# Softmax row sums spread by three bf16 matmuls instead of one fp32 matmul, with the fill-in projections and the key transposes placed anew

## The edit

The sum accm (fp32) is split into three bf16 terms: ACT copies it to bf16 (a_hi), the DVE subtracts that in place, ACT copies the rest (a_mid), and the DVE subtracts that into the bf16 buffer ctxn (the third term). The spread is then three accumulating bf16 matmuls for each half, with ones in bf16, instead of one fp32 matmul for each half. a_hi and a_mid lie in the memory of recip. The spread and the reciprocal move from tile 12 to tile 18, the normalisation from group 5 to group 7, the first rotation from group 2 to group 3. The table FILL is new: more projection matmuls at tiles 1 to 3, 8, 13, 19 and 20, none at 5, 6, 18 and at every third tile from 22 to 58; it still holds 64 in a head. In the last head the 40 matmuls that are left end at tile 29. The key transposes lie at groups 1, 9 and 14 of one head and at group 4 of the next. After the last head the spread stands before the seventh output block instead of the fifth, and the threshold spread at tile 61 instead of 58.

```diff
--- before.py
+++ after.py
@@ -23,16 +23,20 @@
 EPS = 1e-5
 ISQ = 1.0 / math.sqrt(128.0)
 
-T_DEN = 12
+T_DEN = 18
 RING = 12
 NPIECE = 5
 
 
 FILL = [1] * 64
-for _t, _n in ((2, 3), (3, 3), (5, 0), (6, 0), (12, 0), (13, 4), (24, 0), (34, 0), (44, 0), (54, 0)):
+for _t in (5, 6, 18, *range(22, 60, 3)):
+    FILL[_t] = 0
+for _t, _n in ((1, 2), (2, 3), (3, 4), (8, 3), (13, 3), (19, 6), (20, 2)):
     FILL[_t] = _n
 FILL_FIRST = [0] * 8 + [1] * 8 + [2] * 32 + [1] * 16
-FILL_LAST = FILL[:38] + [0] * 26
+FILL_LAST = [n if sum(FILL[:t + 1]) <= 40 else 0 for t, n in enumerate(FILL)]
 
 CTX = {0: [(1, 62)], 1: [(1, 63)], 2: [], 3: [], 4: [(0, 0)], 5: [(0, 1), (0, 2)], 6: [(0, 3), (0, 4)]}
 for _t in range(7, 64):
@@ -87,6 +91,7 @@
     s_sc, s_ex, s_cx, s_ev = sem("s_sc"), sem("s_ex"), sem("s_cx"), sem("s_ev")
     s_pr, s_ac, s_ln, s_nm = sem("s_pr"), sem("s_ac"), sem("s_ln"), sem("s_nm")
     s_sp = [sem(f"s_sp{i}") for i in range(2)]
+    s_hi, s_r1, s_lo = sem("s_hi"), sem("s_r1"), sem("s_lo")
     s_gt, s_gv, s_um, s_cl = sem("s_gt"), sem("s_gv"), sem("s_um"), sem("s_cl")
     s_w = [sem(f"s_w{i}") for i in range(NPIECE)]
     s_pw, s_po = sem("s_pw"), sem("s_po")
@@ -99,7 +104,7 @@
 
     idf = sb("idf_s", [128, 128], F32)
     idb = sb("idb_s", [128, 128], BF16)
-    ones_sq = sb("ones_sq", [128, 128], F32)
+    ones_sq = sb("ones_sq", [128, 128], BF16)
     sel = sb("sel_s", [8, 512], BF16)
     iota_s = sb("iota_s", [64, 1], F32)
     gbc = sb("gbc", [4, 1], F32)
@@ -160,6 +165,10 @@
     bias = [sbo(f"bias{i}", [128, 512], F32) for i in range(2)]
     ostk.close()
 
+    a_hi = recip[:, 0:512].bitcast(BF16)
+    a_mid = recip[:, 512:1024].bitcast(BF16)
     pieces = [wq_t[1][:, :], wq_t[0][:, :], V[:, 0:4096], KT[:, 0:4096], V[:, 4096:8192]]
     outst = [KT[:, 4096 + i * 1024: 4096 + (i + 1) * 1024].bitcast(F32) for i in range(4)]
 
@@ -257,11 +266,17 @@
 
         def spread_sums(j):
             i = DEN[j]
-            t.wait_ge(s_ac, 16 * j + 16)
-            t.matmul(p_sc[i % 2][:, 0:512], ones_sq[:, :], accm[:, 0:512],
-                     start=True, stop=True)._wait_ge(s_ex, i - 1)
-            t.matmul(p_sc[i % 2][:, 512:1024], ones_sq[:, :], accm[:, 512:1024],
-                     start=True, stop=True).then_inc(s_sc, 1)
+            t.wait_ge(s_lo, j + 1)
+            t.wait_ge(s_ex, i - 1)
+            for half in range(2):
+                a, b = half * 512, (half + 1) * 512
+                t.matmul(p_sc[i % 2][:, a:b], ones_sq[:, :], a_hi[:, a:b],
+                         start=True, stop=False)
+                t.matmul(p_sc[i % 2][:, a:b], ones_sq[:, :], a_mid[:, a:b],
+                         start=False, stop=False)
+                mm = t.matmul(p_sc[i % 2][:, a:b], ones_sq[:, :], ctxn[j % 2][:, a:b],
+                              start=False, stop=True)
+            mm.then_inc(s_sc, 1)
 
         def gate_transposes():
             t.wait_ge(s_um, 2)
@@ -307,7 +322,7 @@
                     gate_transposes()
                 if j == 31 and tt == 50:
                     threshold_transpose()
-                if j == 31 and tt == 58:
+                if j == 31 and tt == 61:
                     threshold_spread()
         context(31, 62)
         context(31, 63)
@@ -331,9 +346,9 @@
                     elif pos == 2:
                         t.wait_ge(s_ev, 64)
                     elif pos == 4:
-                        spread_sums(31)
                         t.wait_ge(s_um, 6)
                     elif pos == 6:
+                        spread_sums(31)
                         t.wait_ge(s_ex, DEN[31] + 1)
                 if pc == 4:
                     t.matmul(p_out[pos], u_m[:, pos * 128:(pos + 1) * 128],
@@ -384,10 +399,16 @@
             i = DEN[j]
             p = p_sc[i % 2][:, :]
             s.activation(p, p, AF.Ln)._wait_ge(s_sc, i + 1).then_inc(s_ln, 1)
+            s.activation(recip[:, :], p, AF.Exp, scale=-1.0
+                         )._wait_ge(s_ln, j + 1).then_inc(s_ex, 1)
+        def split_hi(j):
             if j >= 1:
                 s.wait_ge(s_nm, j)
-            s.activation(recip[:, :], p, AF.Exp, scale=-1.0
-                         )._wait_ge(s_ln, j + 1).then_inc(s_ex, 1)
+            s.copy(a_hi, accm[:, :])._wait_ge(s_ac, 16 * j + 16).then_inc(s_hi, 1)
+        def split_mid(j):
+            s.copy(a_mid, accm[:, :])._wait_ge(s_r1, j + 1).then_inc(s_hi, 1)
 
         for c in range(2):
             for half in range(2):
@@ -407,9 +428,15 @@
                              scale=ISQ)._wait_ge(s_sc, i + 1).then_inc(s_ex, 1)
                 if tt == 1 and j > 0:
                     take_context(j - 1)
+                if tt == 7 and j > 0:
+                    split_hi(j - 1)
+                if tt == 12 and j > 0:
+                    split_mid(j - 1)
                 if tt == T_DEN and j > 0:
                     reciprocal_sums(j - 1)
         take_context(31)
+        split_hi(31)
+        split_mid(31)
         reciprocal_sums(31)
 
     def vector_program(v):
@@ -507,10 +534,17 @@
             v.tensor_add(acc[:, :], acc[:, :], pair[g % 3][:, :]
                          )._wait_ge(s_pr, 8 + 16 * j + g + 1).then_inc(s_ac, 1)
 
+        def split_r1(j):
+            v.tensor_sub(accm[:, :], accm[:, :], a_hi)._wait_ge(s_hi, 2 * j + 1).then_inc(s_r1, 1)
+        def split_lo(j):
+            if j >= 2:
+                v.wait_ge(s_sp[j % 2], 16 * (j // 2))
+            v.tensor_sub(ctxn[j % 2][:, :], accm[:, :], a_mid
+                         )._wait_ge(s_hi, 2 * j + 2).then_inc(s_lo, 1)
         def normalise(j):
             v.wait_ge(s_ex, DEN[j] + 1)
-            if j >= 2:
-                v.wait_ge(s_sp[j % 2], 16 * (j // 2))
             v.tensor_mul(ctxn[j % 2][:, :], raw[:, :], recip[:, :]
                          )._wait_ge(s_ev, 2 * j + 2).then_inc(s_nm, 1)
 
@@ -537,24 +571,32 @@
                                  )._wait_ge(s_ex, TILE[j, 4 * g + 3] + 1).then_inc(s_pr, 1)
                 if g > 1:
                     accumulate(j, g - 1)
+                if g == 1 and j > 0:
+                    split_r1(j - 1)
+                if g == 2 and j > 0:
+                    split_lo(j - 1)
                 if j == 0 and g in (3, 6):
                     transpose_k(0, 2 if g == 3 else 3)
-                if j % 4 == 3 and j < 31 and g in (1, 6, 10, 14):
-                    transpose_k(j // 4 + 1, g // 4)
-                if g == 5 and j > 0:
+                if j % 4 == 3 and j < 31 and g in (1, 9, 14):
+                    transpose_k(j // 4 + 1, (1, 9, 14).index(g))
+                if j % 4 == 0 and j > 0 and g == 4:
+                    transpose_k(j // 4, 3)
+                if g == 7 and j > 0:
                     normalise(j - 1)
                 if j < 31:
-                    if g == (2 if j > 0 else 9):
+                    if g == (3 if j > 0 else 9):
                         rotate(j + 1, 0)
                     if g == 11:
                         rotate(j + 1, 1)
-                elif g == 2:
+                elif g == 3:
                     take_gates(0)
             accumulate(j, 15)
             v.wait_ge(s_ac, 16 * j + 15)
             if j > 0:
-                v.wait_ge(s_sc, DEN[j - 1] + 1)
+                v.wait_ge(s_lo, j)
             v.tensor_add(accm[:, :], acc[:, 0:R], acc[:, R:2 * R]).then_inc(s_ac, 1)
+        split_r1(31)
+        split_lo(31)
         normalise(31)
 
         for k in range(64):
@@ -689,10 +731,12 @@
             if new:
                 sy.wait_ge(s_sc, TILE[j, 15] + 1)
                 place_k(h + 1, 0)
+            if j % 4 == 0 and j > 0:
+                place_k(h, 3)
             if j > 0:
                 spill(j - 1)
             if new:
-                for c in range(1, 4):
+                for c in range(1, 3):
                     sy.wait_ge(s_sc, TILE[j, 16 * c + 15] + 1)
                     place_k(h + 1, c)
 
```

## What the kernel has to compute

```python
xn = _layernorm(x)                                   # (2, 4096, 4096)
q = rope((xn @ Wq) split into 32 heads of 128)
blocks = kv_cache[block_table]                       # 512 blocks of 16 keys: 8192 keys, 8 KV heads
K, V = blocks[:, 0], blocks[:, 1]                    # each shared by 4 query heads
scores = einsum('bhsd,bhtd->bhst', q, K) / sqrt(128)
attn = softmax(scores, axis=-1)
ctx = einsum('bhst,bhtd->bhsd', attn, V)
out = x + ctx @ Wo + (xn @ W.T + b) + lora_of_selected_rank(xn)
```

## The kernel as it stood

| what | value |
|---|---|
| time, median of 3 runs | 3316.47 us (3315.58 to 3318.19) |
| the profiled execution's own time, and span of its slowest core | 3317.19 us, 3315.6 us |
| spans of all cores | 3312.5 to 3315.6 us |
| PE busy | 3240.7 us (98%) |
| ACT busy | 2213.8 us (67%) |
| DVE busy | 2131.5 us (64%) |
| chain that ended last | PE 92%, ACT 5%, DVE 1%, issue 1% |
| in 240 to 2300 us, PE / ACT / DVE busy | 2041.6 / 1934.7 / 1781.1 us of 2060 |
| in 2410 to 3316 us, PE / ACT / DVE busy | 902.5 / 0.1 / 86.2 us of 906 |

### One profiled run, no edit

The page is one execution under the profiler, slowest core; times in us unless marked ns, Lnnn a source line. Parts: engine busy times, 40 slices in busy tenths (PEclk is TensorE's granted clock), DMA queues, the critical chain, the costliest instruction groups (busy, mean ns, idle before and its releaser), DMA issues.

```text
span 3315.6 us, 36833 instructions; the slowest of 8 cores (3312.5 to 3315.6 us)
## 1 busy us (share of the span) xinstructions
PE 3240.7 (98%) x14897; PEld 1457.5 (44%) x14897; DVE 2131.5 (64%) x1588; ACT 2213.8 (67%) x2229; POOL 172.2 (5%) x173
## 2 busy tenths in 40 slices
PE   4999999999999999999999999999999999999999
PEld 3444444444444444444444444444344444444444
DVE  6688888888888888888888888888801100110111
ACT  6799999999999999999999999999700000000000
POOL 0000100100010010001001000100000000000000
PEclk9999999999999999999999999999999999999999
DMA  9500511330142133014203302400376646655662
GB/s 257 87 17 17 80 32 29 52 57 17 20 79 35 23 54 55 17 33 67 42 17 55 54 16 39 70 20 17 54 185 130 130 72 125 130 115 93 131 125 57
DMA packets 182305, 224.29 MB, mean 68 GB/s; under 512 B 136688, under 2 KB 137336, under 8 KB 167288
## 3 DMA queue, kind: packets, MB, share of 16 engines
q0 software_dynamic: 23824, 135.80, 24.9%
q1 hardware_dynamic: 158312, 86.14, 9.7%
HBM read 316.78 MB, written 25.17 MB: 103 GB/s over the span
## 4 chain that ended last, share of the span: by engine, by line
PE 92%; ACT 5%; DVE 1%; issue 1%; DMA 0%; SPq 0%; DVEq 0%
PE p_sc L343 13%; PE p_sc L240 13%; PE p_ctx L255 13%; PE p_ctx L253 13%; PE p_sc L243 13%; PE p_q L208 12%; PE p_q L343 7%; PE p_ctx L343 7%; ACT ex L406 1%; ACT raw L381 1%; ACT recip L389 1%; ACT p_sc L386 1%; PE p_sc L263 1%; PE p_sc L261 1%; DVE st L424 0%
## 5 line engine op out<-in xcount | busy, mean ns | idle before, releaser
L406 ACT ACTIVATE ex<-p_sc 128x1024 bf16<-128x1024 f32 x2048 | 2067.3, 1025 | 115.4 <-PE p_sc L243 33.1
L507 DVE TENSOR_TENSOR acc<-acc,pair 128x2048 f32<-128x2048 f32 x480 | 1096.9, 2285 | 3.3
L240 PE MATMUL p_sc<-qt,KT 128*128 128x512 bf16 x2048 | 778.7, 380 | 22.4 <-ACT recip L389 13.3
L536 DVE TENSOR_TENSOR pair<-ex 128x2048 bf16<-128x2048 bf16 x480 | 586.4, 1222 | 300.9 <-ACT ex L406 294.7
L243 PE MATMUL p_sc<-qt,KT 128*128 128x512 bf16 x2048 | 777.9, 380 | 0.0
L253 PE MATMUL p_ctx<-ex,V 128*128 128x512 bf16 x2048 | 777.1, 379 | 0.3 <-ACT ex L406 0.3
L255 PE MATMUL p_ctx<-ex,V 128*128 128x512 bf16 x2048 | 777.1, 379 | 0.0
L208 PE MATMUL p_q<-xnT,wq_t 128*128 128x512 bf16 x2112 | 766.5, 380 | 0.2 <-DVE t L449 0.2
L569 DVE TENSOR_TENSOR KT<-p_sc,xin 128x512 f32<-128x512 f32 x32 | 22.1, 692 | 657.1 <-PE p_sc L343 655.6
L240 PEld LDWEIGHTS p_sc<-qt,KT 128*128 128x128 bf16 x2048 | 200.3, 98 | 299.3 <-ACT ex L406 38.9
L208 PEld LDWEIGHTS p_q<-xnT,wq_t 128*128 128x128 bf16 x2112 | 206.9, 98 | 250.1 <-issue 2.1
(11 more groups left out here) (105 smaller groups left out, 1761.4 us busy)
## 6 DMA issues: line engine op xcount, KB each, us to landing
wq_t<-wq POOLq DMA_DIRECT2D x33, 1024.0 KB, 9.7
xr<-x SPq DMA_DIRECT2D x16, 1024.0 KB, 10.7
xin<-x SPq DMA_DIRECT2D x64, 256.0 KB, 10.7
out<-KT SPq DMA_DIRECT2D x64, 256.0 KB, 10.5
KT<-ktr SPq DMA_DIRECT2D x480, 32.0 KB
wq_t<-wf POOLq DMA_DIRECT2D x13, 1024.0 KB, 9.9
V<-wo POOLq DMA_DIRECT2D x13, 1024.0 KB, 10.8
wq_t<-wo POOLq DMA_DIRECT2D x13, 1024.0 KB, 10.7
```

What stands on the lines that cost most here:

```text
L240: m0 = t.matmul(p_sc[i % 2][:, 0:512], kt, q[:, 0:512], start=True, stop=True)
L406: s.activation(ex[:, e:e + R], p_sc[i % 2][:, :], AF.Exp, scale=ISQ)._wait_ge(s_sc, i + 1).then_inc(s_ex, 1)
L507: v.tensor_add(acc[:, :], acc[:, :], pair[g % 3][:, :])._wait_ge(s_pr, 8 + 16 * j + g + 1).then_inc(s_ac, 1)
L536: v.tensor_add(pair[g % 3][:, :], e01, e23)._wait_ge(s_ex, TILE[j, 4 * g + 3] + 1).then_inc(s_pr, 1)
```

## On the chip

The kernel now needs 0.94% less time.

The changed kernel takes 3286.55 us (median), 3285.21 us at best, against 3317.98 us for the kernel before. The ratio is 0.9906, with a 95% interval of 0.9889 to 0.9922: the change makes the kernel 0.94% faster, 31.4 us by the two medians. The profiled execution took 3285.64 us, its slowest core 3283.9 us. In some executions of every kernel a die ran at a lower clock and the time was far longer: the ratios and the times given in pairs leave those out, and no other median moves by more than 1 us without them.

A forecast was written before the change was run, and what follows sets the result against it. PE's own work plus its short waits on ACT was taken to bound the 32 heads. From 3316.5 us, less 13.3 (spread), less 16 (waits), plus 3 (end), gave 3290 us, range 3281 to 3307.

The forecast's parts named there:

- The spread: In each head, six bf16 matmuls (1.29 us) replace PE's 1.72 us fp32 spread: 0.43 us less, 13.3 us over 31 spreads.
- The waits for ACT: In the heads, PE's waits for the reciprocal (13.3 us) and exponentials (6.9 us) should go; 16 of 20.2 us counted.
- ACT's two new copies: In each head, two added ACT copies take 2.0 us and will bring back some of PE's removed waits.
- strongest case against: Each copy delays score buffers 1.0 us, two matmuls cover 0.43; PE waits 0.57 us twice a head: 3325 us; slower 0.06.
- ACT can carry the copies on average: In each head, ACT's work, with exponentials at 0.95 us each, makes about 66 us against PE's 70.5 us.
- The DVE: In the heads, the DVE's two subtractions fit into its idle time and lie ahead of tile 18; no time added.
- The end and the last head: After the last head, copies, subtractions, spread, logarithm and reciprocal end at 2412.7 against 2410.1 before: plus 2.6, say 3 us.

## Afterwards

### Why the prediction came true, and where it was off

The forecast was 3290 us, in a range of 3281 to 3307; the measured time is 3286.55 us, 0.94% faster than the kernel before. The main cause: PE is the limit through the 32 heads, and a head fell from 71.77 to 70.54 us, because PE's matmuls there take 0.42 us less and its waits for ACT, 0.96 us before, are down to 0.16. Between two spans that differ by 31.7 us the 30 full intervals from head to head give 35.5, and the start, the last head and the end take 3.8 back.

**The spread: right.** The prediction took 0.43 us a head for replacing the fp32 spread (1.72 us of PE) by six bf16 matmuls (1.29 us). With the fp32 spread alone put back into the changed kernel a head took 70.96 us instead of 70.54, 0.42 more, and the kernel 3297.2 us instead of 3286.6. PE's time in a head is the sum of the steps from one matmul's start to the next, so a count of matmuls prices such a change. The Trainium skill, FP8 and Floating Point Precision, TensorE Precision Notes, says that true FP32 makes four passes through the array; by that rule, and with one pass for a bf16 matmul, three bf16 terms are three passes against four, an estimate. The trace agrees: 0.86 us for one fp32 half, 0.65 us for three bf16 matmuls, each 0.215.

**The waits for ACT: right in kind, too small.** The prediction counted 16 of the 20.2 us that the waits' rows show. The heads gave back 1.23 - 0.42 = 0.81 us each, 24 us in the 30 full intervals. What was mis-sized is the wait itself. A row of waits begins where the previous matmul's drawn length ends, 0.38 us after its start, but the next one could have started 0.22 us after it: each wait costs 0.16 us more than its row says. The wait for the reciprocal, 0.43 us by its row, was 0.60 us from start to start, and that for exponentials 0.36 instead of 0.20. Together that is 0.96 us a head; 0.16 us of it still stands in the kernel after, which leaves 0.80 us. The prediction also read the table against a row of ones, five and six matmuls more. Against the old table it is two more at either place: six instead of four behind the spread, nine instead of seven at tiles 1 to 3. Two matmuls are 0.43 us, and the reciprocal's 0.60 less 0.43 is the 0.16 us that is left.

**ACT's two new copies: free, and only because of the table.** The prediction set 4 us aside for them, and its strongest case against was that each copy keeps PE waiting for 0.57 us. That needs nothing more than the projection matmuls lying elsewhere: with one instead of three of them behind each copy PE waited twice a head, a head took 71.23 us (0.69 more) and the kernel 3309.5 us. Each copy so left cost 0.35 us, less than was feared. With all the old amounts in the table a head took 72.04 us and the kernel 3329.1 us. Both runs give the same balance: 71.77, less 0.42 for the spread, plus 0.69 for the bare copies, is 72.04; the table then takes off 1.50, which is the 0.69 and the 0.81 of old waits, to 70.54. This leaves nothing for the later place of the spread or of the first rotation. That ACT can carry the copies on average was rightly judged from the step of exponentials in a row and not from their length of 1.02 us. The step itself is shorter than the 0.95 us taken: 17 exponentials in a row in the last head took 15.79 us, 0.92 each. The Trainium skill, ScalarE: Activation LUTs, "What ACT_TABLE_LOAD costs", puts an activation with immediate operands at 186 ns + 0.833 ns for each element, and the overlap of two in a row at 93 ns; for 1024 elements that makes an estimate of 1039 and 946 ns. The trace agrees on the length, with 1037 ns for the new copies, but not on the step, for which the measured 0.92 us stands.

**The DVE: the step that was missing.** The prediction said that the subtractions fit into the DVE's idle time, which is true (with the transposes back in one head and one store reordered the kernel took 3287.8 us), and gave the new places of the transposes no price at all. They were worth 43 us. The old places with the new, later normalisation took 3328.8 us: in SyncE's queue the store of the context waits for the normalisation and stands ahead of the DMAs that place the second piece of keys, the DVE waited 43.0 us in all for those before its third transpose, and the first such head took 82.1 us. PE's own loss there was 34 us of waits and 11 us of matmuls at half the clock behind them. So this part of the hit was luck: the sum was right because the change happened to contain what kept a side effect of its own from arising; nothing in the prediction would have told the two cases apart.

**The end and the last head.** The prediction put 3 us more on the chain after the last head, through copy, subtraction, copy, subtraction. The seventh output block starts 9.9 us after the last addition to the sums, 7.1 before: 2.8 us more, of which 2.4 remain behind the last head. The difference was right, but neither chain. The new one was put at 8.3 us, with 1.5 for the spread up to the logarithm; it measured 2.8, as the spread ran at half the clock. The old one was put at 5.7 us, up to the end of the reciprocal; but PE, behind its own spread at half the clock, was busy with the two blocks ahead for 1.4 us more. The two errors, 1.6 and 1.4 us, cancel, which is luck too. The prediction also counted a gain for the last head like for any other, where that head lost 0.8 us: its projection matmuls end eight tiles earlier, so the exponentials set the pace in 21 tiles instead of 12 (0.4 us), and 15 matmuls instead of 10 ran at half the clock (1.2 us). Four longer heads, which wait for keys (1.5 us), and the start (0.6 us) had no term either.

The forecast gain was 26.3 us and the measured one 31.4 (31.7 between the spans). The miss is a sum of errors of either sign: 8 us too little for the waits, against some 3 us for the last head, the keys and the start.

### What to carry to other kernels

Where PE is full and another engine has a few long extra pieces in each round, put independent matmuls right behind each of these pieces, one by one: here the table was worth 1.50 us a head at the same number of matmuls. Price a wait from start to start of the matmuls and not by the idle time after the last one's drawn end. When an operation moves later, look in each in-order queue for the entry that waits for it, and at what stands behind that entry: here a store that waited 6 us longer stopped the key DMAs behind it, and that would have cost more than the whole gain. Count what PE's idle time does to its clock as well: it was a quarter of that cost.

### What the runs showed of the hardware

The six matmuls of the last spread took twice the time of the others. The table by stretches, kernel after; the first row is the stretch in the last head, behind the wait for the thresholds. The columns are window, its length, busy us (instructions) of PE, PEld, DVE, ACT and POOL, the granted clock, the DMA share and GB/s.

```profile
2343.82:2350.60 6.78, 5.73 (x15) 2.06 (x16) 4.00 (x8) 3.08 (x3) 0.00 (x0) 0.50 0.00 0
...
2366.00:2370.00 4.00, 4.00 (x20) 1.82 (x19) 3.52 (x2) 0.19 (x1) 0.00 (x0) 1.00 1.05 233
...
2374.70:2377.30 2.60, 2.60 (x6) 0.72 (x6) 0.00 (x0) 0.00 (x0) 0.00 (x0) 0.50 1.11 372
2379.70:2384.00 4.30, 4.30 (x21) 1.94 (x22) 1.15 (x1) 0.00 (x0) 0.18 (x1) 1.00 1.01 264
```

After 2.88 us without work the granted clock stood at 0.50, which is the 1.2 GHz level, for these six (0.43 us a step instead of 0.215), and at 1.00, 2.4 GHz, again behind the next wait of 2.25 us. So the wait for the split sum cost its 2.9 us and about 1.2 us more. The kernel before has the same two stretches, behind the thresholds and in its last spread:

```profile
2380.93:2384.30 3.37, 3.37 (x10) 1.19 (x9) 2.39 (x2) 2.23 (x3) 0.00 (x0) 0.50 1.01 190
...
2406.08:2407.80 1.72, 1.72 (x4) 0.50 (x3) 0.00 (x0) 0.00 (x0) 0.00 (x0) 0.50 0.87 219
```

There the fp32 spread came after 2.05 us without work, and from 0.3 us into it the clock stood at 0.50: the spread took 3.3 us instead of 1.72, 1.5 us more. So the three bf16 terms save more at the low clock (0.7 us) than in a head (0.42 us).
